# Attention's order of work, split scores and weighted means, folded biases and row numbers in a fused token, attention and expert kernel

### What is the reference?

```python
h = concatenate([tok(x), txt], axis=1)                 # 64 x 164 x 128
# first attention, 8 heads of 16
qkv = layernorm(h) @ Wqkv.T + bqkv
q, k = rope(q), rope(k)
h = h + softmax(q @ k.T * 16 ** -0.5) @ v @ Wproj.T + bproj
xin = layernorm(h)
# second attention, no biases, no rope
x1 = layernorm(xin, ln1_g, ln1_b)
x = xin + softmax((x1 @ wq) @ (x1 @ wk).T * 16 ** -0.5) @ (x1 @ wv) @ wo
# experts
x2 = layernorm(x, ln2_g, ln2_b)
gate_v, gate_i = top_k(softmax(x2 @ wr), 2)            # divided by their sum
pos = place of the choice in its expert's list; keep = pos < C
y = gelu(buf @ w1 + b1) @ w2 + b2                      # buf: the kept rows of each expert
out = h + x + sum over the two choices of y * gate * keep
```

### Which lines change?

All engines get a new order in `half`. TensorE's scores and weighted means can be issued for one group of four heads at a time (`groups`), and fewer idle products stand between. The turned image of the first attention gets a buffer of its own (`imT`) and a bank of its own (bank 3). In the first attention the biases of queries, keys and values move into the projection: normalized channels sum to zero, so the last row of the weights is subtracted from all rows, the last row of `imT` is held at 1, and the biases stand in the weights' last row. The value copy of the first attention goes from VectorE to ScalarE, and the two key copies of the second from ScalarE to VectorE. In the experts the row numbers are no longer copied by VectorE: GpSimd reads them from the block itself, one block ahead, and VectorE adds the bias to the results of the block before. The place of a choice is stored instead of a kept flag, and compared with the capacity when the weights are formed.

```diff
@@ TensorE
-            def scores(p, a, n, s, half):
+            def scores(p, a, n, s, half, groups=(0, 1)):
...
-                for g in range(2):
+                for g in groups:
...
-            def weighted(p, a, n):
+            def weighted(p, a, n, groups=(0, 1)):
...
             def half(light, heavy, more=True):
                 lp, la, lnum = light
+                experts = False
                 if heavy:
                     hp, ha, hn = heavy
-                    scores(hp, ha, hn, 0, 0)
+                    experts = ha == 0 and not first(hn)
                 if la == 1:
                     out_project(lp, 0, lnum)
                     if heavy:
+                        scores(hp, ha, hn, 0, 0)
                         scores(hp, ha, hn, 0, 1)
-                        scores(hp, ha, hn, 1, 0)
-                        scores(hp, ha, hn, 1, 1)
+                    if not first(lnum):
+                        counts(lp, lnum - 1)
+                    if heavy:
+                        scores(hp, ha, hn, 1, 0, (0,))
                     pe.wait_ge(xh_ready[lp], c2(lnum, 1))
                     turn(lp, 0, xh[lp], xT_ps[lp])
-                    if not first(lnum):
-                        counts(lp, lnum - 1)
+                    if heavy:
+                        scores(hp, ha, hn, 1, 0, (1,))
                     project(lp, 1, lnum)
-                    idle_products(lp, 2)
-                    for s in range(2):
-                        for i in range(2):
-                            max_scores(lp, 1, lnum, s, i)
-                            if heavy and s == 1:
-                                idle_products(hp, 1 + 1 * i)
-                        if heavy and s == 0:
-                            weighted(hp, ha, hn)
-                            idle_products(hp, 2)
-                        if heavy and ha == 0 and not first(hn) and s == 0:
-                            turn_rows(hp, hn - 1)
+                    if heavy:
+                        scores(hp, ha, hn, 1, 1, (0,))
+                    max_scores(lp, 1, lnum, 0, 0)
+                    if heavy:
+                        scores(hp, ha, hn, 1, 1, (1,))
+                    max_scores(lp, 1, lnum, 0, 1)
+                    max_scores(lp, 1, lnum, 1, 0)
+                    if heavy:
+                        weighted(hp, ha, hn, (0,))
+                        idle_products(hp, 1)
+                    max_scores(lp, 1, lnum, 1, 1)
+                    if heavy:
+                        weighted(hp, ha, hn, (1,))
+                        idle_products(hp, 2)
+                    max_turn(lp, 1, lnum)
+                    if experts:
+                        turn_rows(hp, hn - 1)
+                        idle_products(hp, 1)
+                        logits(hp, hn - 1)
+                    elif heavy:
+                        idle_products(hp, 2)
                 else:
                     if more:
                         pe.wait_ge(xh_ready[lp], c2(lnum, 0))
-                        if not first(lnum):
-                            pe.wait_ge(oT_ready[lp], c2(lnum - 1, 1))
-                        turn(lp, 0, xh[lp], xT_ps[lp])
+                        turn(lp, 3, xh[lp], xT_ps[lp])
+                    if heavy:
+                        scores(hp, ha, hn, 0, 0)
...
@@ ScalarE, half
                 if la == 1:
+                    if heavy:
+                        exponentials(hp, ha, hn, 0, 0)
+                        exponentials(hp, ha, hn, 0, 1)
                     copy_turned(lp, 1, lnum)
...
-                    act.activation(qkb[lp][:, :, :].rearrange("p (b g) n -> p b (g n)", b=2), R[lp][:, 0:2, 0:2 * N],
+                    act.activation(qkb[lp][:, 0:2, :], bank(lp, 0, 128, 0, 2 * N).rearrange("p (g n) -> p g n", g=2),
                                    ACT.Identity).then_inc(qkb_ready[lp], 1)
                     act.activation(qk[lp][:, 0:2, :], bank(lp, 0, 128, 0, 2 * N), ACT.Identity).then_inc(qk_copied[lp], 1)
-                    act.activation(qk[lp][:, 2:4, :], bank(lp, 1, 128, 0, 2 * N), ACT.Identity, bias=onerow[:, 0:1]
-                                   ).then_inc(qk_copied[lp], 1)
...
+                    act.wait_ge(k_step[lp], lnum * 2 + 2)
+                    copy_values(lp, v_ready1)
...
@@ VectorE
-                    if m == 0:
-                        dve.wait_ge(rope_step[p], n * 3 + 1)
-                        dve.tensor_tensor(rt[p][:, 0:4, :], rt[p][:, 0:4, :], ropeb[:, :, :], ALU.add).then_inc(rope_step[p], 1)
...
+            def copy_keys(p, n):
+
+                dve.wait_ge(qkv_ps[p], n * 3 + 3)
+                k = bank(p, 1, 128, 0, 2 * N).rearrange("p (g n) -> p g n", g=2)
+                dve.tensor_copy(qkb[p][:, 2:4, :], k).then_inc(k_step[p], 1)
+                dve.tensor_scalar(qk[p][:, 2:4, :], k, onerow[:, 0:1], None, ALU.add).then_inc(k_step[p], 1)
...
                 if la == 1:
+                    if not first(lnum):
+                        top_two(lp, lnum - 1)
                     add_residual(lp, 0, lnum)
                     statistics(1, lp, lnum, h1)
                     if not first(lnum):
-                        top_two(lp, lnum - 1)
+                        one_hot(lp, lnum - 1)
                     normalize(1, lp, lnum, h1, 1, xh, xh_ready)
-                    if not first(lnum):
-                        one_hot(lp, lnum - 1)
-                    if next_image:
-                        look_at_image(heavy[0], heavy[2] + 1)
                     if not first(lnum):
                         read_counts(lp, lnum - 1)
                         find_slots(lp, lnum - 1)
+                    if later and lp == 0:
+                        look_at_image(0, lnum + 1)
+                    if later and lp == 1:
+                        normalize_image(0, lnum + 1)
+                    copy_keys(lp, lnum)
+                    for s in range(2):
+                        for i in range(2):
+                            maxima(lp, 1, lnum, s, i)
+                    if heavy:
+                        denominators(*heavy)
+                        inverses(*heavy)
+                    add_maxima(lp, 1, lnum)
+                    if heavy:
+                        spread_inverses(*heavy)
+                        weighted_means(*heavy)
...
@@ experts: VectorE, then GpSimd
-                dve.wait_ge(number_used, m * RING + (p + 1))
-                dve.tensor_copy(number[p][:, :], ex[p][:, H:ROW]).then_inc(number_done, 1)
-
-            def results(m, p, look):
-                dve.wait_ge(ey_out[p], m * 16 + 16)
-                dve.wait_ge(ey_ps, m * 4 + p + 2)
+
+            def results_before(m, p, look):
+                q = (p - 1) % RING
+                dve.wait_ge(ey_out[q], m * 16 + 16)
+                dve.wait_ge(ey_ps, m * 4 + p + 1)
...
+            def row_numbers(m, p):
+                pool.wait_ge(rows_in[p], m * 16 + 16)
+                pool.wait_ge(ey_out[p], m * 16 + (32 if p == RING - 1 else 16))
+                settled(pool)
+                pool.tensor_scalar(eu[p][:, :], ex[p][:, H:ROW], BIG, None, ALU.add).then_inc(number_used, 1)
...
```

More of the change, by code:

```diff
@@ L120, in program @@
         rs = [two(f"rs{l}", [HALF, 2, 2]) for l in ln]
+        imT = two("imT", [128, N])
         xhT = two("xhT", [128, N])
@@ L560, in turn @@
                 ins.then_inc(done, 1)
-            def scores(p, a, n, s, half):
[L565 to L569, removed]
-                for g in range(2):
+            def scores(p, a, n, s, half, groups=(0, 1)):
+                if groups[0] == 0:
+                    if s == 0:
+                        pe.wait_ge(keys_ready[p], c2(n, a))
+                        pe.wait_ge(qm_ready[p], c2(n, a))
+                    else:
+                        pe.wait_ge(exp_done[p], c8(n, a, 0, half))
+                for g in groups:
                     for j in (2 * half, 2 * half + 1):
@@ L650, in turn_rows @@
                 pe.wait_ge(x2_ready[p], c1(n))
+                pe.wait_ge(exp_done[p], c8(n, 1, 1, 1) if isinstance(n, int) and n == B // 2 - 1 else c8(n + 1, 0, 1, 0))
                 turn(p, 1, x2[p][:, :, 0, 0:H], x2T_ps[p])
@@ L721, in half @@
                         idle_products(hp, 1)
[L722 to L731, removed]
+                    if experts:
+                        logits(hp, hn - 1)
+                    if more:
+                        max_turn(lp, 0, lnum)
+                        if heavy:
+                            idle_products(hp, 1)
             def tail(n):
@@ L822, in copy_turned @@
                 if a == 0:
-                    act.activation(xhT[p][:, :], bank(p, 0, 128, 0, N), ACT.Identity).then_inc(xT_ready[p], 1)
+                    act.activation(imT[p][0:H - 1, :], bank(p, 3, H - 1, 0, N), ACT.Identity).then_inc(xT_ready[p], 1)
                 else:
@@ L835, in copy_logits, with copy_values @@
                                ACT.Identity).then_inc(lg_ready[p], 1)
+            def copy_values(p, done):
```

(91 more changed lines are left out.)

157 lines of the change are left out of this document (74 added, 83 removed).

### Where does the old version spend its time?

How to read it: one execution, slowest core, us unless ns; L and a number is a source line. 1 busy time by engine, 2 the same in 40 slices (tenths; PEclk the granted TensorE clock), 3 DMA queues, 4 the chain that set the end, 5 groups by cost and what they waited for, 6 DMA issues and landing times.

```text
span 2703.5 us, 65694 instructions
## 1 busy us (share of the span) xinstructions
PE 2265.0 (84%) x19725; PEld 1838.5 (68%) x19726; DVE 1832.6 (68%) x5210; ACT 1057.7 (39%) x2481; POOL 1488.6 (55%) x1834
## 2 busy tenths in 40 slices
PE   4639899999989999898999998999895999899950
PEld 3427676777676777676777676777774888888850
DVE  3446777777777777777777777777774555555558
ACT  0013444434444444444434444444442544455430
POOL 0223656656666666656656666566665555555540
PEclk9758999999999999999999999999996999999985
DMA  7880000000000000000000000000003565411127
GB/s 182 193 172 9 15 15 20 12 11 12 12 14 17 13 12 11 11 11 14 10 9 9 10 11 12 11 9 9 10 9 97 173 200 151 133 37 30 30 58 196
DMA packets 182119, 133.01 MB, mean 49 GB/s; under 512 B 43037, under 2 KB 161386, under 8 KB 182089
## 3 DMA queue, kind: packets, MB, share of 16 engines
q10 hardware_dynamic: 89760, 62.00, 9.8%
q1 hardware_dynamic: 55752, 58.56, 7.2%
q0 software_dynamic: 36576, 12.07, 2.4%
HBM read 78.98 MB, written 68.51 MB: 55 GB/s over the span
## 4 chain that ended last, share of the span: by engine, by line
PE 43%; DVE 18%; issue 17%; POOL 9%; ACT 6%; DMA 2%; SPq 2%; POOLq 1%; ACTq 1%; DVEq 1%
PE ps L572 10%; PE ps L631 6%; PE ps L580 6%; PE ps L645 4%; POOL choice_y L1069 4%; PE ps L638 4%; DVE wide L1287 4%; PE ps L612 3%; PE ps L583 2%; DVE mx L1189 2%; PE ps L621 2%; DVE qkb L1295 2%; POOL eu L1065 2%; ACT big L817 2%; ACT qkb L858 2%
## 5 line engine op out<-in xcount | busy, mean ns | idle before, releaser
L817 ACT ACTIVATE big<-ps 82x656 f32<-82x656 f32 x512 | 364.5, 712 | 846.6 <-PE ps L572 846.6
L572 PE MATMUL ps<-qm,wide 128*82 128x164 f32 x4096 | 648.2, 310 | 28.5 <-DVE qm L1342 27.1
L572 PEld LDWEIGHTS ps<-qm,wide 128*82 128x82 f32 x4096 | 574.1, 155 | 84.7 <-issue 50.6
L1189 DVE TENSOR_REDUCE mx<-ps 82x4 f32<-82x656 f32 x512 | 413.1, 835 | 129.6 <-PE ps L612 120.8
L1018 POOL DMA_INDIRECT slots_x<-x,scu x256 | 366.7, 1432 | 157.1 <-issue 156.8
L1069 POOL DMA_INDIRECT choice_y<-big,eu x228 | 249.6, 1095 | 222.4 <-DVE big L1425 193.7
L913 ACT ACTIVATE big<-ps,b1c 128x128 f32<-128x128 f32 x912 | 261.0, 368 | 263.1 <-PE ps L769 260.3
L1038 POOL TENSOR_TENSOR qk<-wide 128x656 f32<-128x656 f32 x64 | 143.8, 2246 | 307.2 <-DVE wide L1287 307.2
L769 PE MATMUL ps<-big,wide 128*128 128x128 f32 x1824 | 263.1, 287 | 37.3 <-DVE big L1418 34.3
L769 PEld LDWEIGHTS ps<-big,wide 128*128 128x128 f32 x1824 | 222.2, 192 | 74.9 <-issue 42.2
L638 PE MATMUL ps<-zeros,ident 128*128 128x512 bf16 x703 | 253.4, 423 | 0.0
(11 more groups left out here) (177 smaller groups left out, 3441.3 us busy)
## 6 DMA issues: line engine op xcount, KB each, us to landing
wide<-in_w SPq DMA_DIRECT2D x128, 256.0 KB
slots_x<-zeros ACTq DMA_DIRECT2D x4, 5289.0 KB, 56.4
big<-slots_x ACTq DMA_DIRECT2D x228, 64.5 KB
choice_y<-zeros ACTq DMA_DIRECT2D x32, 328.0 KB
store<-in_x SPq DMA_DIRECT2D x64, 108.0 KB
big<-choice_y ACTq DMA_DIRECT2D x16, 320.0 KB
wide<-choice_y ACTq DMA_DIRECT2D x16, 320.0 KB
slots_x<-x,scu POOLq DMA_INDIRECT x256, 4.1
```

The source lines that it names most:

```text
L572: ins = pe.matmul(bank(p, j, HALF, g * N, (g + 1) * N), keys[p][:, j, g, s * HALF:(s + 1) * HALF], qm[p][:, g, :], start=True, stop=True)
L817: act.activation(pT[p][:, s, 4 * half:4 * half + 4, :].rearrange("p (b g) n -> p b (g n)", b=2), R[p][0:HALF, 2 * half:2 * half + 2, 0:2 * ...
L1189: dve.tensor_reduce(mx[p][:, s, :].rearrange("p (g j r) -> p j g r", g=2, j=4)[:, b:b + 2, :, HD], R[p][0:HALF, b:b + 2, 0:2 * N].rearrang ...
```

### How long did it take before?

| | before |
|---|---|
| median of three runs | 2703.82 us |
| profiled execution: its own time / its span | 2705.22 us / 2703.5 us |
| TensorE matmul busy | 2265.0 us (84%) |
| TensorE weight load busy | 1838.5 us (68%) |
| VectorE busy | 1832.6 us (68%) |
| ScalarE busy | 1057.7 us (39%) |
| GpSimd busy | 1488.6 us (55%) |
| mean granted TensorE clock | 0.936 |

### What happened to the run time?

New time over old: 0.936, so faster.

The changed kernel took 2531.32 us (median of four runs, 2529.15 to 2536.24) against 2704.44 us before: a ratio of 0.936, 95% interval 0.9344 to 0.9377. The profiled execution took 2536.24 us with a span of 2534.4 us.

| stretch of the span | before | after | difference |
|---|---|---|---|
| start to the first projection of attention | 175.9 us | 179.1 us | +3.2 |
| to the last weighted mean (attention) | 1868.2 us | 1721.2 us | -147.0 |
| to the first product of the experts | 38.2 us | 37.1 us | -1.1 |
| to the last first-layer product of the experts | 525.4 us | 506.1 us | -19.3 |
| to the end | 95.8 us | 90.9 us | -4.9 |

What follows compares the result with a forecast made beforehand. The prediction took TensorE to set attention's pace, waiting on a chain in the two stretches that begin a second attention. 2704 - 106 (attention) - 5 (experts) + 3 (constants) = 2596 us, between 2520 and 2685.

Steps and rivals of the forecast that it cites:

- the sum: Whole kernel: 2704 - 106 (attention) - 5 (experts) + 3 (constants) = 2596 us.
- the attention term: Loop over image pairs: 3.3 us a round saved of up to 7.3, times 32 rounds, 106 us.
- 3.8 us of idle products: Attention round: fillers fall from 22 to 13, 9 x 0.42 = 3.8 us that can go.
- 3.5 us of idle time: Two stretches beginning a second attention: 15.54 and 16.69 us, TensorE busy 13.53 and 15.21; this idle time can go.
- new waits for the output projection: Attention: the output projection now precedes the scores; its waits leave about half of up to 7.3 us a round.
- the way to the slower side: Around attention's projection: fewer fillers, clock falls in the second stretch too, 2.4 us more a round, about 2780 us; slower 0.14.
- about 1.0 us of slack: Two stretches beginning a first attention: 13.15 and 11.40 us, TensorE busy 12.62 and 10.92 us, so little slack.
- taking the row numbers off VectorE: Experts: they wait 34.3 us for VectorE's slot copies; this may give 5 us.
- larger constants for the biases: Constants for the biases: their larger size costs about 3 us.

### Why was the prediction right?

Predicted were 2596 us and a range of 2520 to 2685; measured 2531.3. The direction, the place and the mechanism were right. The clock was not in the sum and the experts were priced too low, so 65 of the 173 us gained were not forecast, and the result lies 11 us inside the lower end of the range.

**The main cause.** A second attention's beginning ran through a chain from the output projection over residual, statistics, normalize and projection to the row maxima, with TensorE waiting on it. The new order shortens the chain and puts the other image's scores into its gaps. At full clock the round of the loop over image pairs went from 57.0 to 53.5 us, which over 32 rounds is 112 us of the 147 that attention gained; 2.85 of the 3.5 us lie in the two stretches that begin a second attention. Undoing one piece of the change to attention in the changed kernel (2531.3 us) cost 48 to 134 of the 173 us. With the first scores back ahead of the output projection the round at full clock was 55.8 us (2630.8 us in all); with the choice of experts back in the chain 55.4 us (2665.3 us); with scores and weighted means whole 54.8 us (2612.0 us); with the key copies back on ScalarE 54.1 us (2579.6 us). The losses add up to more than the gain, so they are not shares of it: each edit lengthened the round at full clock and also brought back falls of the clock (18, 30, 22 and 5 of them).

**The size of the attention term was partly luck.** The prediction added 3.8 us of idle products (matrix products of zeros, never read) and 3.5 us of idle time in a round and kept about half, 3.3 us, because new waits for the output projection would take the rest. At full clock 3.5 us went: 1.7 us by TensorE's busy time and 1.8 us by its idle time. The wait that it named did come: TensorE's matmuls wait 1.9 us a round for the input of the output projection, which had no such wait before. But half was a guess that no row gave, and the round of 56.8 us from which the 3.5 us were read was 2.3 us short of a whole one and had a fall of the clock in it.

**The clock was the missing term.** The prediction named it only as the way to the slower side. Before, the granted clock fell to half in every second round (15 times in 30 rounds) and stood there for 102 us in all; after, it fell once, for 7 us. The mean round went from 58.00 to 53.58 us, so beside the 3.5 us of order 0.91 us a round came from the clock, 29 us in all. The attention term of 106 us, 3.3 us a round, came near what the round lost at full clock (3.5) and missed the clock.

**The fillers were misjudged.** The sum counted 3.8 us a round of idle products as time that could go. With 8 of 22 a round removed from the kernel before and nothing else changed, it took 2707.2 us against 2705.6: no gain. The two stretches that begin a second attention lost 0.38 and 0.30 us, and the clock fell twice as often (30 times) and took that back. In the changed kernel, with 13 idle products a round, real work stands in those waits and the clock fell once. The changed kernel with all 22 was not run, so how the 2.85 us of these two stretches divide between fewer idle products and the order is open.

**Where there was little to win.** The two stretches that begin a first attention were given about 1.0 us of slack together. They went from 12.92 to 11.94 and from 13.02 to 13.36 us, 0.64 us net. Folding the biases into the projection, alone on the kernel before, took 0.38 and 0.41 us from them and nothing from the others; with fewer falls of the clock (7 in place of 15) it made 37 us (2669.0 us). What else moved these two stretches was not tried.

**The experts were mis-sized.** The prediction gave 5 us for taking the row numbers off VectorE. The stage went from 525.4 to 506.1 us, and the tail behind it from 95.8 to 90.9 us. One view over the whole stage, before and after (length, then busy time of TensorE's matmuls, its weight loads, VectorE, ScalarE and GpSimd, the granted clock and DMA):

```profile
2082.00:2608.00 526.00, 488.24 (x3861) 448.78 (x3862) 287.07 (x909) 261.66 (x912) 300.71 (x447) 1.00 0.36 101
```

```profile
1937.00:2444.00 507.00, 472.56 (x3864) 450.44 (x3864) 252.65 (x682) 262.03 (x913) 312.09 (x447) 0.98 0.37 105
```

TensorE's weight loads are the same work (448.8 and 450.4 us), and the time in which no weights were loaded, the length less that, fell from 77.2 to 56.6 us. Before, TensorE's products of the first layer waited 37.3 us, 34.3 of them for VectorE's slot copies; after, they waited 20.2 us, 17.1 of them for ScalarE and 1.1 for VectorE. The transposes of the slots stand so after (count, busy us, mean ns, idle before; the 9.9 us are one wait at the start of the stage):

```profile
L780 PE MATMUL ps<-ident,big 128*128 128x128 f32 x228 | 64.1, 281 | 23.8 <-DMA big<-slots_x 13.5 <-issue 9.9
```

So the wait for VectorE, which the prediction had in sight and priced at 5 us, went almost whole, and other waits took part of its place: the 17.1 us for ScalarE (0.4 before), and 13.5 us at the transposes for the DMA that brings the slots (0.4 before), 11.2 of these in the first third of the stage. That third did not get shorter (175.6 us before and 178.4 us after for the same products); the gain lies in the other two. Which of the edits did it (row numbers read by GpSimd a block ahead, or the bias of the results added a block later) was not tried.

**The cost of the constants was not shown.** The larger constants for the biases were put at 3 us. The stretch from the start to the first projection of attention did grow by 3.2 us, but with the biases folded alone it took 176.5 us against 175.9 before, and with 8 idle products a round removed alone, which leaves the constants as they were, it took 179.5 us. That the number came out near 3 is luck.

### What carries over to other kernels?

When an engine is busy 90% of the time and still waits on a chain through other engines, look for what stands in that chain without belonging to it (here the choice of experts, and whole blocks of another image's work), move it beside the chain, and cut the independent work small enough to fit the gaps. Fillers in an engine's waits may be holding its clock up, so try replacing them by real work and not only removing them: here 8 of 22 a round, taken away alone, changed nothing (ratio 1.0) and doubled the falls of the clock. Read a loop's rounds one by one before taking a mean: two kinds of round in turn (57.0 and 59.1 us) showed a clock term that the average hid.

### What did the runs show of the hardware?

In the kernel before, TensorE's granted clock fell though no single wait ahead of the fall was long. This is the stretch around such a fall, in a second attention's beginning, in slices of 1 us (TensorE's busy time is the second number, the clock the third from the end):

```profile
1042.00:1043.00 1.00, 0.62 (x6) 0.13 (x5) 0.78 (x6) 0.85 (x2) 0.99 (x2) 1.00 0.00 0
1043.00:1044.00 1.00, 0.32 (x6) 0.13 (x8) 0.73 (x2) 1.00 (x4) 0.88 (x2) 1.00 0.00 0
1044.00:1045.00 1.00, 1.00 (x28) 0.83 (x32) 0.82 (x2) 0.98 (x3) 0.90 (x1) 1.00 0.00 0
1045.00:1046.00 1.00, 1.00 (x18) 0.32 (x10) 0.71 (x3) 0.67 (x2) 0.70 (x2) 0.69 0.12 29
1046.00:1047.00 1.00, 1.00 (x7) 0.32 (x5) 0.01 (x1) 0.00 (x0) 1.00 (x1) 0.50 0.25 51
```

The clock goes from 2.4 to 1.2 GHz after 1045 us and rises again during the slice at 1052 (0.50 at 1051, 0.90 at 1052); the longest wait in the 5 us ahead of it is 0.68 us. The round before it had the same waits and no fall. A round with a fall took 59.05 us before against 57.02 without, and in the changed kernel 55.63 us against 53.50; with 8 of the 22 idle products a round removed alone, the stretch behind each fall, which begins the next image's first attention, took 14.73 us in place of 13.02. The Trainium skill, "TensorE: Matmul & The Clock Gate", section "A second HAM failure mode: psum-queue depth-cycling", tells of another kernel, which cycled through PSUM banks, that frequent short idle times between its groups of matmuls made the clock swing between the two levels. This case's trace agrees as far as that the fall came behind waits of only 0.38 and 0.68 us; here these were waits for copies by ScalarE, and since the round before had them too, they are not shown to be the cause. How much denser the work must be to hold the clock, no run here shows.
